# The last tile's scores in other PSUM banks, and each tile's sums ahead of the next maxima

## The edit

The last tile's scores are written to `ps_proj[0]`, `ps_proj[1]`, `ps_m` and, for the fourth group of heads, `ps_s[0]`. TensorE issues the first three banks right behind the scores of tile 14, then weighs tile 13, then writes the fourth bank behind a semaphore of its own, and then weighs tiles 14 and 15. On VectorE the reciprocal of tile 12 goes ahead of the maxima of tile 13, that of tile 13 ahead of the maxima of tile 14, and the maxima of tile 15 stay ahead of the reciprocal of tile 14. The loops in front and all that follows are the same.

```diff
--- before.py
+++ after.py
@@ -166,6 +166,11 @@
         ps_m = bank("ps_m", [P, 512])
         ps_m4 = ps_m[:, :].rearrange("p (g l) -> p g l", g=G)
         v2_heads = ps_m[:, :].rearrange("p (q b d) -> p q b d", b=2, d=DH)
+        ps_last = [b[:, :].rearrange("p (g l) -> p g l", g=G) for b in (*ps_proj, ps_m)] + [ps_s[0]]
+
+        def score_banks(n, t):
+
+            return ps_last if isinstance(n, int) and n * T + t == NB * T - 1 else ps_s
 
         def sem(name):
             return es.enter_context(nc.semaphore(name))
@@ -193,6 +198,7 @@
             "qkv2_done", "qkv2_ready", "v2_ready", "s2_done", "s2_ready", "p2_exp"))
         pt_done, pt_ready, o2_done, o2_read, heads_out, heads_in = (sem(n) for n in (
             "pt_done", "pt_ready", "o2_done", "o2_read", "heads_out", "heads_in"))
+        last_s_done = sem("last_s_done")
         lg_done, lg_taken, lg_ready = sem("lg_done"), sem("lg_taken"), sem("lg_ready")
         oh_ready, pref_done, plan_ready, xf_ready, scattered = (sem(n) for n in (
             "oh_ready", "pref_done", "plan_ready", "xf_ready", "scattered"))
@@ -443,11 +449,12 @@
             def exps(n, t):
 
                 wait(act, pv_done, n * T + t - 1)
+                banks = score_banks(n, t)
                 for k in range(G):
                     act.wait_ge(max_done, n * T * G + t * G + k + 1)
                     for g in range(G):
                         h = G * g + k
-                        last = nc.scalar.activation(e_sb[:, t % 2, h * L:(h + 1) * L], ps_s[k][:, g, :], ACT.Exp,
+                        last = nc.scalar.activation(e_sb[:, t % 2, h * L:(h + 1) * L], banks[k][:, g, :], ACT.Exp,
                                                     bias=nmax[:, t % 2, h:h + 1], scale=1.0,
                                                     accum_out=zsum[:, t % 2, h:h + 1])
                     last.then_inc(exp_done, 1)
@@ -588,9 +595,12 @@
 
             def maxima(n, t):
                 dve.wait_ge(s_done, n * T + t + 1)
+                banks = score_banks(n, t)
                 for k in range(G):
+                    if banks is ps_last and k == G - 1:
+                        dve.wait_ge(last_s_done, 1)
                     nc.vector.tensor_reduce(nmax[:, t % 2, :].rearrange("p (g k) -> p k g", k=G)[:, k, :],
-                                            ps_s[k][:, :, :], AX, ALU.max, negate=True).then_inc(max_done, 1)
+                                            banks[k][:, :, :], AX, ALU.max, negate=True).then_inc(max_done, 1)
 
             def sums(n, t):
                 dve.wait_ge(exp_done, n * T * G + (t + 1) * G)
@@ -735,12 +745,14 @@
                 batch(n, FIRST)
                 assert own[1] == DVE_CHAIN, own
             chain(start + (NB - 1) * DVE_CHAIN, 0)
-            for t in range(AFTER, T):
+            for t in range(AFTER, T - 1):
+                sums(NB - 1, t - 1)
                 maxima(NB - 1, t)
-                sums(NB - 1, t - 1)
                 if t == AFTER:
                     take_v(NB - 1, T - 2)
                     take_v(NB - 1, T - 1)
+            maxima(NB - 1, T - 1)
+            sums(NB - 1, T - 2)
             sums(NB - 1, T - 1)
             take_attn(NB - 1)
 
@@ -957,6 +969,19 @@
                         last = mm(ps_s[k][:, g, :], kt[r, b % 2, g, rows], q_now[r, g, :], start=True, stop=True,
                                   skip_group_check=True)
                 last.then_inc(s_done, 1)
+
+            def last_scores(some):
+                rows = slice((TPB - 1) * P, TPB * P)
+                pe.wait_ge(v_ready, NB * T)
+                pe.wait_ge(lg_taken, NB - 1)
+                if G - 1 in some:
+                    pe.wait_ge(exp_done, (NB * T - 2) * G + 1)
+                for g in range(G):
+                    for k in some:
+                        r = slice(DH * k, DH * (k + 1))
+                        last = mm(ps_last[k][:, g, :], kt[r, (BLK - 1) % 2, g, rows], q_now[r, g, :], start=True,
+                                  stop=True, skip_group_check=True)
+                return last
 
             def weigh(n, t):
 
@@ -1085,11 +1110,15 @@
             batch(0, 0)
             with pe.Fori(1, NB) as n:
                 batch(n, FIRST)
-            for t in range(AFTER, T):
+            for t in range(AFTER, T - 1):
                 scores(NB - 1, t)
                 if t == AFTER:
                     project_v(NB - 1, BLK - 1)
-                weigh(NB - 1, t - 1)
+                    weigh(NB - 1, t - 1)
+            last_scores(range(G - 1)).then_inc(s_done, 1)
+            weigh(NB - 1, T - 3)
+            last_scores(range(G - 1, G)).then_inc(last_s_done, 1)
+            weigh(NB - 1, T - 2)
             weigh(NB - 1, T - 1)
```

## What the kernel has to compute

```python
q = (queries @ Wq + bq).reshape(N, L, H, D)      # N=4, L=128, H=16, D=32
k = (keys @ Wk + bk).reshape(N, S, H, D)         # S=2048
v = (values @ Wv + bv).reshape(N, S, H, D)
sm = jnp.einsum('nlhd,nshd->nlhs', q, k) / math.sqrt(D)
sm = jax.nn.softmax(sm, axis=1)
attn = jnp.einsum('nlhs,nshd->nlhd', sm, v).reshape(N, L, H * D)
return attn @ Wo + bo
...
x = x + _L0_xattn_ref(_layernorm(x), ctx_1024, ctx_1024, ...)
x = x + _L0_attn_ref(_layernorm(x), ...)
x = x + _L0_ffn_ref(_layernorm(x), ...)
```

## The kernel as it stood

| | |
|---|---|
| time, median of 3 runs | 837.64 us (835.86 to 838.77) |
| the profiled execution's own time | 837.58 us, span 835.9 us |
| PE (TensorE) busy | 756.5 us, 91% |
| ACT (ScalarE) busy | 409.0 us, 49% |
| DVE (VectorE) busy | 389.4 us, 47% |
| POOL (GpSimd) busy | 173.1 us, 21% |
| chain that ended last | PE 89%, DMA 3%, DVE 3%, issue 2%, ACT 2% |

### Profiler output for the unedited kernel

One profiled execution on the slowest core, in us unless ns is written; L12 is line 12 of the kernel. 1 busy time (PEld: TensorE's weight loads), 2 busy tenths in 40 slices (PEclk: granted clock), 3 DMA queues, 4 the chain that ended last, 5 costly groups with the idle time before them and its releaser, 6 DMA issues.

```text
span 835.9 us, 20933 instructions
## 1 busy us (share of the span) xinstructions
PE 756.5 (91%) x8112; PEld 631.2 (76%) x8112; DVE 389.4 (47%) x789; ACT 409.0 (49%) x2110; POOL 173.1 (21%) x140
## 2 busy tenths in 40 slices
PE   4999999999999999999998999999857439999991
PEld 4888888879788878978887887888735337686760
DVE  6455554554656435466653455665512622222221
ACT  1466667864777767466865854777640100000000
POOL 4023224321232222122422221223110010000002
PEclk9999999999999989999999999999958659999996
DMA  8161400000021000002010000010019149999503
GB/s 290 65 228 53 164 27 27 27 27 26 27 60 45 28 27 27 27 27 53 26 53 29 27 27 27 29 50 27 2 48 380 27 176 343 349 337 344 198 13 113
DMA packets 40016, 81.08 MB, mean 97 GB/s; under 512 B 12529, under 2 KB 12529, under 8 KB 39921
## 3 DMA queue, kind: packets, MB, share of 16 engines
q1 hardware_dynamic: 38320, 74.52, 25.7%
q0 software_dynamic: 1600, 5.24, 1.8%
HBM read 70.58 MB, written 9.18 MB: 95 GB/s over the span
## 4 chain that ended last, share of the span: by engine, by line
PE 89%; DMA 3%; DVE 3%; issue 2%; ACT 2%; POOL 1%; POOLq 0%; SPq 0%; DVEq 0%; ACTq 0%
PE ps_proj L926 22%; PE ps_proj L940 22%; PE ps_s L957 9%; PE ps_s L1144 8%; PE ps_pv L971 8%; PE ps_pv L1155 7%; PE ps_m L1042 4%; PE ps_m L1025 2%; PE ps_m L902 2%; ACT e_sb L450 2%; PE ps_m L992 2%; DMA ctx_raw<-in_ctx_t 1%; PE ps_m L1031 1%; DMA yg<-slots_y,slot_i 1%; PE ps_m L1062 1%
## 5 line engine op out<-in xcount | busy, mean ns | idle before, releaser
L450 ACT ACTIVATE e_sb<-ps_s,nmax 128x128 f32<-128x128 f32 x1024 | 359.2, 405 | 181.6 <-DVE nmax L592 181.6
L450 ACT ACTIVATION_READ_ACCUMULATOR e_sb<-ps_s,nmax 128x1 f32 x1024 | 250.0, 244 | 0.0
L592 DVE TENSOR_REDUCE nmax<-ps_s 128x4 f32<-128x512 f32 x256 | 159.1, 686 | 82.3 <-PE ps_s L957 82.2
L369 POOL TENSOR_TENSOR v_scaled<-v_raw,rz 128x512 f32<-128x512 f32 x64 | 68.0, 1062 | 449.2 <-DVE rz L597 293.7
L926 PE MATMUL ps_proj<-ctx_hi,wk_hi 128*128 128x256 f32 x512 | 149.1, 291 | 4.8 <-POOL ctx_lo L360 4.8
L926 PE MATMUL ps_proj<-ctx_lo,wk_hi 128*128 128x256 f32 x512 | 145.9, 285 | 0.0
L926 PE MATMUL ps_proj<-ctx_hi,wk_lo 128*128 128x256 f32 x512 | 145.7, 285 | 0.0
L940 PE MATMUL ps_proj<-wv_hi,ctx_hi 128*128 128x512 f32 x256 | 105.6, 412 | 0.0
L926 PEld LDWEIGHTS ps_proj<-ctx_hi,wk_hi 128*128 128x128 f32 x512 | 99.1, 194 | 8.3 <-POOL ctx_lo L360 5.2
L940 PE MATMUL ps_proj<-wv_lo,ctx_hi 128*128 128x512 f32 x256 | 100.9, 394 | 0.0
L940 PE MATMUL ps_proj<-wv_hi,ctx_lo 128*128 128x512 f32 x256 | 100.7, 393 | 0.0
(11 more groups left out here) (133 smaller groups left out, 674.7 us busy)
## 6 DMA issues: line engine op xcount, KB each, us to landing
w<-in_w SPq DMA_DIRECT2D x18, 2048.0 KB, 9.0
ctx_raw<-in_ctx_t SPq DMA_DIRECT2D x32, 512.0 KB, 3.3
wqkv<-in_wqkv_t SPq DMA_DIRECT2D x1, 3072.0 KB, 15.1
slots_x<-s SPq DMA_DIRECT2D x11, 256.0 KB, 4.3
b<-in_b SPq DMA_DIRECT2D x9, 256.0 KB, 10.9
xs<-slots_x SPq DMA_DIRECT2D x9, 256.0 KB, 8.7
slots_y<-y POOLq DMA_DIRECT2D x9, 256.0 KB, 7.0
wkv_raw<-in_wk SPq DMA_DIRECT2D x1, 1024.0 KB, 5.8
```

What stands on the lines that cost most here:

```text
L369: nc.gpsimd.tensor_tensor(out=v_scaled[:, t % 2, :].rearrange("p (h d) -> p h d", d=DH), in0=v_raw[:, t % 4, :].rearrange("p (h d) -> p h ...
L450: last = nc.scalar.activation(e_sb[:, t % 2, h * L:(h + 1) * L], ps_s[k][:, g, :], ACT.Exp, bias=nmax[:, t % 2, h:h + 1], scale=1.0, accum ...
L592: nc.vector.tensor_reduce(nmax[:, t % 2, :].rearrange("p (g k) -> p k g", k=G)[:, k, :], ps_s[k][:, :, :], AX, ALU.max, negate=True).then_ ...
```

## On the chip

Change in run time: -0.37%.

The changed kernel takes 833.78 us (median of 11 runs, 831.57 to 834.96); the kernel before takes 836.56 us in the same comparison (11 runs, 835.19 to 838.77). The ratio of the means (833.50 and 836.61) is 0.9963, with a 95% interval of 0.9950 to 0.9976. So the change saves 0.0037 x 836.56 = 3.1 us, between 2.0 and 4.2; the two medians by themselves differ by 2.8 us.

The account below looks back on a forecast made before the run. At the end of the last batch's attention a ring of three engines (ScalarE, TensorE, VectorE) was taken to set the pace. Removing ScalarE's 3.07 us idle gave 837.6 - 3.0 = 834.6 us, range 832.4 to 837.2.

Parts of the forecast that it names:

- The sum: Whole kernel: ScalarE's idle time before the last tile's exponentials, 3.07 us, goes; 837.6 - 3.0 = 834.6 us.
- the end of a block: ScalarE, exponentials of the tile before the last: run from 604.56 for 5.71 us, to 610.27.
- Everything behind moves along: Behind the last exponentials: weighing, output projection, local attention, routing and experts stay as they were; weight loads come as much earlier.
- The reason given for the wait: Last tile's scores on TensorE: may be written only after 610.27, because both tiles use the same four banks.
- The sums first: VectorE's sums ahead of the maxima: the weighing of the tile in front runs from about 604.6, not 607.74.
- The cost of three banks: TensorE, last tile's scores: 24 of 32 matmuls take 0.9 us behind the preceding scores, written by about 604.6.
- The clock, the named way to end slower: TensorE, idle longer between 606 and 612, regains 2.4 GHz later: about 4 us lost, 838.6 us; chance of slower 0.06.

## Afterwards

### Why the prediction was right

The main cause of the gain is that ScalarE's idle time between the exponentials of the last two tiles (14 and 15) is gone. Before, TensorE wrote no score of tile 15 until all four banks of tile 14 had gone through ScalarE, which then waited 3.08 us for scores and a maximum. The changed kernel writes the first three banks beforehand, and the step from the first exponential of tile 14 to that of tile 15 falls from 8.78 to 5.49 us. With the old wait put back and the new banks kept, the step was 8.67 us and the ratio to the kernel before 1.0001 (0.9990 to 1.0012).

- **The sum.** The forecast took ScalarE's idle time, 3.07 us (written as 3.0 in the sum), off 837.6 us, to 834.6. Measured were 833.78 us and a saving of 3.1 us (2.0 to 4.2). The forecast lies 0.8 us too high by its base: the 837.6 us were a median of three runs, and over eleven the kernel before takes 836.56, from which the same sum gives 833.5. In the traces the step saves 3.29 us. The 0.22 us beyond the forecast are the end of a block: it counted 5.71 us for a tile's exponentials, to the end of the last reading of the sum, but without a gap the next tile begins 16 x 0.343 = 5.49 us after the last one, while that reading still runs. The Trainium skill (ScalarE: Activation LUTs, section "What ACT_TABLE_LOAD costs") states that back-to-back activations overlap, by about 93 ns. The trace agrees that they overlap, but not on a fixed size: in the changed kernel the ACT row at 610.27 is 0.45 us long and the next begins 0.34 us after it, 0.11 us of overlap, while near the start of the stream (605.48) a row of 0.36 us is followed after 0.34 us, 0.02 us, and near its end (615.40) one of 0.55 us after 0.34 us, 0.21 us. About 0.08 us are lost again up to the start of the last weighing, which leaves 3.21.
- **Everything behind moves along.** This was forecast, and the trace shows it: from the start of the last weighing to the end there are 215.3 us in both traces.
- **The reason given for the wait.** It was said that the scores had to wait for 610.27 because both tiles use the same four banks. That step was too coarse. Sharing the banks only puts each bank's new scores behind that bank's own exponentials. With the old banks kept and each written as soon as its own quarter of the exponentials was done, the kernel took 833.90 us, ratio 0.9959, with the same step of 5.50 us. The cost lay in one wait for all four banks. That kernel too weighed tile 13 early; without this it was not tried. The Trainium skill (PSUM — Partial Sum Buffer, section "PSUM bank collisions raise a hardware error") asks that two engines be kept apart by bank and quadrant of partitions, and calls "by bank" the simple version; that run does so by bank, and no run here tried it finer.
- **The sums first.** It was told as a step of the gain that tile 13 is weighed some 3 us earlier. It is, but the gain doesn't need it. With VectorE's new order alone the kernel kept its time (ratio 0.9998), and without it the new banks gave all that was measured (833.07 us, ratio 0.9958): even in its late place the weighing ends 1.2 us before the exponentials that overwrite its input.
- **The cost of three banks.** Given as 0.9 us behind the scores of tile 14, three quarters of 1.17 us for four banks. Their rows run for 1.09 us (604.07 to 605.16), hardly less than four banks, but they begin 0.20 us before the scores of tile 14 end (604.27), so they are done 0.89 us behind these. The figure came out with a working that didn't hold, which is luck.
- **The clock, the named way to end slower.** The forecast feared that TensorE, idle for longer between 606 and 612, would get its 2.4 GHz back later. It is idle for longer there: it is busy for 1.3 of these 6 us, and was for 3.5 before. But its granted clock fell to 1.2 GHz in the same stretch in both kernels, and came back no later. In these stretches of the kernel before the columns are the stretch and its length, the busy time of PE, PEld, DVE, ACT and POOL (and their instructions), then the granted clock as a share of full speed, and what the DMA engines did:

```profile
606.00:608.00 2.00, 0.26 (x8) 0.29 (x12) 0.42 (x2) 2.00 (x13) 1.05 (x1) 0.93 0.00 0
608.00:610.00 2.00, 1.68 (x32) 1.22 (x24) 0.00 (x0) 2.00 (x14) 0.00 (x0) 0.50 0.00 0
...
626.00:628.00 2.00, 2.00 (x4) 0.74 (x3) 0.00 (x0) 0.00 (x0) 0.00 (x0) 0.50 1.03 416
628.00:630.00 2.00, 1.52 (x4) 0.45 (x2) 0.45 (x1) 0.00 (x0) 0.00 (x0) 0.95 1.01 395
```

and of the changed kernel:

```profile
606.00:608.00 2.00, 1.30 (x16) 0.96 (x8) 2.00 (x5) 2.00 (x13) 0.00 (x0) 1.00 0.00 0
608.00:610.00 2.00, 0.00 (x0) 0.00 (x0) 1.21 (x3) 2.00 (x14) 0.00 (x0) 0.61 0.00 0
...
624.00:626.00 2.00, 2.00 (x4) 0.82 (x3) 0.00 (x0) 0.00 (x0) 0.00 (x0) 0.62 1.02 412
626.00:628.00 2.00, 0.85 (x2) 0.02 (x1) 1.08 (x2) 0.00 (x0) 0.00 (x0) 1.00 1.04 396
```

As the clock has two levels, the shares place the fall (an estimate) near 607.7 before and 608.4 in the changed kernel, and the return near 628.2 and 625.5, which is 7.5 us behind the start of the last weighing in both. Ahead of the fall TensorE had been idle from 603.7 to 607.7 in the kernel before, while in the changed kernel it worked up to 607.9, most of the time. The output projection takes 5.99 us (6.00 before), and the two projections behind it 5.68 and 3.85 us (5.69 and 3.85 before), so the loss feared in the second did not come. The longer idle time cost nothing: the weighings of tiles 14 and 15 ran at half clock before as well, and take 1.93 to 1.94 us each in both kernels.

### What to carry to other kernels

Where an engine idles at the border of two tiles, look first at how coarse the wait is that its feeder stands in. A wait for each buffer, in the order in which they come free, may give all that spare buffers would. Before an order is changed, ask what waits for the thing that is moved: here a weighing came 3 us earlier and, with the new banks, nobody had been waiting for it. And when a change of 3 us is read from two single traces, measure from a mark just ahead of it, since the way to that mark varied by as much.

### What the runs showed of the hardware

**Score matmuls cost by rounds, not by number.** The four heads of a round use different row groups of TensorE (32 rows each). At full clock, 32 matmuls in rounds of four took 1.17 us and 24 in rounds of three 1.09 us; 8 of one row group alone took 1.12 us (changed kernel) and 1.15 us (the kernel on the old banks with a wait for each). At half clock, the first maxima started 2.14 us after the scores began, both with four heads a round (the kernel before) and with three (the new banks with the old wait). Leaving one head out of each round therefore saved next to nothing. The Trainium skill (TensorEngine Tiling (Array Packing), section "Key Properties") states that different tiles of the array can load weights and multiply in parallel, and the trace agrees. Splitting a bank off into a piece of its own cost another 1.12 us of TensorE, free here only because TensorE was idle.

**The way to the mark varies, and the clock is most of it.** In six traces the first exponential of tile 14 started at 602.32 to 605.34 us, with like work ahead of it. That spread of 3.0 us is as large as the gain. The early one is the kernel with the new banks and the old order of the sums; the other five lie within 1.0 us. Near 291 us, where the loop over the batches turns, TensorE stands idle for 3.0 to 3.4 us in all six. Behind it the granted clock is at half in five of them and at full in the early one. The rows (columns as in the clock's above) are those of the changed kernel and of the early one:

```profile
296.00:300.00 4.00, 4.00 (x27) 3.10 (x20) 2.64 (x5) 2.29 (x13) 0.24 (x1) 0.50 0.00 0
```

```profile
296.00:300.00 4.00, 4.00 (x19) 3.29 (x19) 2.50 (x5) 4.00 (x24) 2.06 (x2) 1.00 0.00 0
```

The scores and the V projection behind that idle time take 2.09 and 7.70 us in the changed kernel and 1.17 and 5.66 us in the early one, 3.0 us in all; about 1.0 us of that lead is lost again near 445 us. The length of the idle time doesn't decide it: it is 3.00 us in the early one and also in the kernel before, which got the half clock. What does decide it stays open.
